# Cross attention on one core: output projections in the bank of the turned rows and queries, and new orders on four engines

### What is the reference?

```python
def _L0_xattn_ref(queries, keys, values, Wq, bq, Wk, bk, Wv, bv, Wo, bo):
    N_HEADS, HEAD_DIM = 16, 16
    ...
    q = (queries @ Wq + bq).reshape(B, L, N_HEADS, HEAD_DIM).transpose(0, 2, 1, 3)
    k = (keys @ Wk + bk).reshape(B, S, N_HEADS, HEAD_DIM).transpose(0, 2, 1, 3)
    v = (values @ Wv + bv).reshape(B, S, N_HEADS, HEAD_DIM).transpose(0, 2, 1, 3)
    scores = jnp.einsum('bhld,bhsd->bhls', q, k) * HEAD_DIM ** (-0.5)
    weights = jax.nn.softmax(scores, axis=-1)
    out = jnp.einsum('bhls,bhsd->bhld', weights, v)
    out = out.transpose(0, 2, 1, 3).reshape(B, L, 256)
    return out @ Wo + bo

x = x + _L0_attn_ref(_layernorm(x), ...)
x = x + _L0_xattn_ref(_layernorm(x), ctx_1024, ctx_1024, ...)
x = x + _L0_ffn_ref(_layernorm(x), ...)
```

### Which lines change?

The output projection no longer writes bank 2 of `psE` (`psC`) but one half of `psA` for each row, so it waits until the queries have been read from `psA` (`q_done`), and the next rows are turned only when the residual additions have read the projections (`x2_done`). The scores no longer wait for the residual additions, and the projection no longer for the exponentials. The scores' function is split in two, `scores` and `subtract_maxima`. For the second row the two halves of the rough scores are made in the other order. The order of the operations in the loop is another one on TensorE, VectorE, ScalarE and GpSimd. No operation is added or taken away, and none has another shape.

```diff
--- before.py
+++ after.py
@@ -576,7 +576,7 @@
         psO = ps("a_psO", [P, 512])
         psM = ps("a_psM", [P, 2, 512])
         psE = ps("a_psE", [P, 4, 512])
-        psK, psV, psC = psE[:, 0], psE[:, 1], psE[:, 2]
+        psK, psV = psE[:, 0], psE[:, 1]
 
         ctx_dma = [sem("a_ctx_even"), sem("a_ctx_odd")]
         dve_tally = sem("a_dve_tally")
@@ -712,16 +712,16 @@
             def body(i, parity, on):
                 if on(1):
                     rstd_of(i + 1)
-                if on(-2):
-                    route(i - 2)
-                if on(-1):
-                    join(i - 1, 1)
-                if on(1):
-                    narrow_queries(i + 1, 1 - parity)
                     narrow_keys(i + 1, 1 - parity)
                     bias_out(i + 1)
                 if on(-3):
                     rstd3_of(i - 3)
+                if on(-1):
+                    join(i - 1, 1)
+                if on(-2):
+                    route(i - 2)
+                if on(1):
+                    narrow_queries(i + 1, 1 - parity)
                 if on(0):
                     join(i, 0)
             run_skewed(eng, units, LEAD, TAIL, body, DRAIN)
@@ -793,27 +793,26 @@
                 last.then_inc(parts_done, 1)
 
             def body(i, parity, on):
-                other = 1 - parity
                 if on(1):
                     norm_of(i + 1)
+                if on(0):
+                    values(i, parity)
+                    maxima_turned(i, 0)
+                if on(1):
+                    keys(i + 1, 1 - parity)
+                    rows_turned(i + 1)
                 if on(-1):
                     parts_of(i - 1, 1)
-                if on(1):
-                    rows_turned(i + 1)
                 if on(0):
                     weights(i, 0, 0)
                     weights(i, 0, 1)
                 if on(1):
-                    queries(i + 1, other)
-                    keys(i + 1, other)
+                    queries(i + 1, 1 - parity)
                 if on(0):
                     maxima_turned(i, 1)
                     parts_of(i, 0)
                     weights(i, 1, 0)
                     weights(i, 1, 1)
-                if on(1):
-                    values(i + 1, other)
-                    maxima_turned(i + 1, 0)
             run_skewed(eng, units, LEAD, TAIL, body, DRAIN)
 
         @block.vector
@@ -847,7 +846,7 @@
 
             def maxima(u, r, pair):
 
-                eng.wait_ge(max_ps, u * 4 + r * 2 + pair + 1)
+                eng.wait_ge(max_ps, u * 4 + r * 2 + (1 if pair == r else 2))
                 need(eng, nmaxT_ps, u * 2 + r)
                 out = nmax[:, 64 * pair:64 * pair + 64].rearrange("p (q c) -> p q c", c=32)[:, :, 0:4]
                 eng.tensor_reduce(out, psM[:].rearrange("p q (k s) -> p q k s", k=4), AX.X, ALU.max, negate=True).then_inc(nmax_done, 1)
@@ -872,7 +871,7 @@
                 eng.wait_ge(wo_ps, u * 2 + r + 1)
                 eng.wait_ge(bo_done, u + 1)
                 row = x_all[:, u * 2 + r, :]
-                eng.tensor_tensor(row, psC[:, 0:D], row, ALU.add).then_inc(x2_done, 1)
+                eng.tensor_tensor(row, psA[:, r * D:(r + 1) * D], row, ALU.add).then_inc(x2_done, 1)
 
             def stats3_of(u):
 
@@ -904,34 +903,35 @@
             def body(i, parity, on):
                 if on(1):
                     stats_of(i + 1)
+                if on(-2):
+                    residual(i - 2, 0)
                 if on(0):
                     maxima(i, 0, 0)
                 if on(1):
                     mean_of(i + 1)
+                if on(-3):
+                    dot_of(i - 3)
                 if on(0):
                     maxima(i, 0, 1)
-                if on(-1):
-                    turned_round(i - 1, 0)
-                    normalise(i - 1, 0)
                 if on(-2):
                     residual(i - 2, 1)
-                if on(0):
-                    maxima(i, 1, 0)
-                if on(-3):
-                    mean3_of(i - 3)
+                if on(-1):
+                    turned_round(i - 1, 0)
                 if on(-2):
                     stats3_of(i - 2)
-                if on(-3):
-                    keep_of(i - 3)
+                if on(-1):
+                    normalise(i - 1, 0)
                 if on(0):
                     maxima(i, 1, 1)
+                    maxima(i, 1, 0)
+                if on(-2):
+                    mean3_of(i - 2)
                 if on(-1):
                     turned_round(i - 1, 1)
+                if on(-2):
+                    keep_of(i - 2)
+                if on(-1):
                     normalise(i - 1, 1)
-                if on(-2):
-                    dot_of(i - 2)
-                if on(-1):
-                    residual(i - 1, 0)
             run_skewed(eng, units, LEAD, TAIL, body, DRAIN)
 
         @block.tensor
@@ -945,6 +945,7 @@
             def turn_rows(u):
                 eng.wait_ge(hn_done, u + 1)
                 need(eng, q_done, u)
+                need(eng, x2_done, 2 * (u - 3) + 2)
                 for ch in range(DC):
                     for r in range(2):
                         last = eng.transpose(psA[:, (ch * 2 + r) * P:(ch * 2 + r + 1) * P], hn[:, r, ch * P:(ch + 1) * P], ident[:])
@@ -960,7 +961,8 @@
 
             def keys(u, parity):
                 eng.wait_ge(ctx_dma[parity], (u - parity) * 8 + 16)
-                need(eng, p_done, 4 * (u - 1) + 1)
+                need(eng, k_done, u)
+                need(eng, p_done, 4 * (u - 2) + 3)
                 for m in range(DC):
                     for ch in range(DC):
                         last = eng.matmul(psK[:, m * 2 * P:(m + 1) * 2 * P], w_k[:, ch, m * P:(m + 1) * P], cT[:, parity, ch],
@@ -977,7 +979,7 @@
             def rough_scores(u, parity, r, pair):
                 eng.wait_ge(k_bf_done, u + 1)
                 eng.wait_ge(q_bf_done, u + 1)
-                if pair == 0:
+                if pair == r:
                     need(eng, nmaxT_done, u * 2 + r)
                 else:
                     eng.wait_ge(nmax_done, u * 4 + r * 2 + 1)
@@ -996,20 +998,19 @@
 
             def scores(u, parity, r):
                 eng.wait_ge(q_done, u + 1)
+                eng.wait_ge(k_done, up_to(u + 2, units))
                 if r == 0:
+                    eng.wait_ge(v_done, u + 1)
                     need(eng, p_done, 4 * u)
-                    eng.wait_ge(k_done, u + 1)
-                    eng.wait_ge(v_done, u + 1)
-                    need(eng, x2_done, 2 * (u - 1))
                 else:
-                    need(eng, p_done, 4 * u + 2)
-                    eng.wait_ge(k_done, up_to(u + 2, units))
-                    need(eng, x2_done, 2 * (u - 1) + 1)
+                    eng.wait_ge(p_done, 4 * u + 2)
                 for ch in range(DC):
                     for q in range(4):
                         rows = slice(32 * q, 32 * q + 32)
                         eng.matmul(psE[:, q, ch * 2 * P:(ch + 1) * 2 * P], kT[rows, parity, ch, r, :], qz[rows, parity, :, ch, r, :],
                                    start=ch == 0, stop=False, skip_group_check=True)
+
+            def subtract_maxima(u, r):
                 eng.wait_ge(nmaxT_done, u * 2 + r + 1)
                 for k in range(4):
                     for q in range(4):
@@ -1033,42 +1034,42 @@
 
             def project_out(u, r):
                 eng.wait_ge(oT_done, u * 2 + r + 1)
-                eng.wait_ge(p_done, up_to(4 * (u + 1) + 2 * r + 2, 4 * units))
+                eng.wait_ge(q_done, up_to(u + 3, units))
                 need(eng, x2_done, u * 2 + r)
                 for ch in range(DC):
-                    last = eng.matmul(psC[:, 0:D], oT[:, r, ch, :], w_o[:, ch, :], start=ch == 0, stop=ch == DC - 1)
+                    last = eng.matmul(psA[:, r * D:(r + 1) * D], oT[:, r, ch, :], w_o[:, ch, :], start=ch == 0, stop=ch == DC - 1)
                 last.then_inc(wo_ps, 1)
 
             def body(i, parity, on):
-                other = 1 - parity
-                if on(1):
+                if on(1):
+                    keys(i + 1, 1 - parity)
                     turn_rows(i + 1)
                 if on(0):
+                    rough_scores(i, parity, 1, 1)
+                if on(-1):
+                    weigh(i - 1, 1 - parity, 1)
+                if on(0):
                     scores(i, parity, 0)
-                    rough_scores(i, parity, 1, 1)
+                    subtract_maxima(i, 0)
+                    rough_scores(i, parity, 1, 0)
                 if on(1):
                     queries(i + 1)
-                    keys(i + 1, other)
                 if on(0):
                     turn_maxima(i, 1)
+                    weigh(i, parity, 0)
+                    scores(i, parity, 1)
                 if on(-1):
                     project_out(i - 1, 0)
-                if on(0):
-                    weigh(i, parity, 0)
-                if on(1):
```

(80 more changed lines are left out.)

### What did one profiled run look like?

How to read it: one execution, slowest core, us unless ns; L and a number is a source line. 1 busy time by engine, 2 the same in 40 slices (tenths; PEclk the granted TensorE clock), 3 DMA queues, 4 the chain that set the end, 5 groups by cost and what they waited for, 6 DMA issues and landing times. The chain is left out here.

```text
span 1743.0 us, 73682 instructions
## 1 busy us (share of the span) xinstructions
PE 1569.7 (90%) x27833; PEld 1278.7 (73%) x27833; DVE 1394.2 (80%) x2886; ACT 1191.6 (68%) x2617; POOL 879.3 (50%) x1810
## 2 busy tenths in 40 slices
PE   6999999996999999999999999999999837999997
PEld 5888888884777777777777777777777624888886
DVE  5999999983889899999999989899999844655552
ACT  3666666653887777777777777777777731666663
POOL 4666666652455555555656555656555534111111
PEclk9999999996999999999999999999999965999998
DMA  5540000000011101111101111100111133022121
GB/s 154 159 122 0 0 0 0 0 1 19 20 39 38 36 26 34 36 36 36 36 28 33 36 36 36 36 29 31 36 36 36 30 123 103 33 83 81 67 77 58
DMA packets 70989, 79.46 MB, mean 46 GB/s; under 512 B 7985, under 2 KB 61042, under 8 KB 70898
## 3 DMA queue, kind: packets, MB, share of 16 engines
q1 hardware_dynamic: 69362, 74.05, 13.5%
q0 software_dynamic: 1536, 4.10, 0.7%
HBM read 42.34 MB, written 35.92 MB: 45 GB/s over the span
## 5 line engine op out<-in xcount | busy, mean ns | idle before, releaser
L853 DVE TENSOR_REDUCE a_nmax<-a_psM 128x8 bf16<-128x1024 f32 x256 | 311.2, 1215 | 71.7 <-PE a_psM L989 71.7
L782 ACT ACTIVATE a_pT<-a_psE 128x1024 f32<-128x1024 f32 x256 | 248.1, 1021 | 44.7 <-PE a_psE L1017 38.3
L792 ACT ACTIVATE a_parts<-a_psO,a_half_rows 128x256 f32<-128x256 f32 x512 | 200.5, 474 | 79.9 <-PE a_psO L1029 77.6
L860 DVE RECIPROCAL a_rden<-a_parts 128x256 f32<-128x256 f32 x128 | 222.7, 1740 | 5.2 <-POOL a_parts L695 5.1
L684 POOL TENSOR_SCALAR a_qz_bf<-a_qz 128x1024 bf16<-128x1024 f32 x64 | 67.1, 1048 | 238.5 <-ACT a_qz L752 217.4
L695 POOL TENSOR_TENSOR a_parts<-a_parts 128x512 f32<-128x512 f32 x128 | 162.7, 1271 | 26.8 <-ACT a_parts L792 26.8
L709 POOL TENSOR_TENSOR a_prod<-x_rows,a_router 128x512 f32<-128x512 f32 x64 | 81.4, 1272 | 145.0 <-DVE x_rows L875 145.0
L340 DVE TENSOR_TENSOR g_X<-g_X,g_fac 128x256 f32<-128x256 f32 (+1 forms) x384 | 153.6, 400 | 0.8
L1011 PE MATMUL a_psE<-a_qz,a_kT 32*128 32x256 f32 x2048 | 147.7, 401 | 5.7 <-DVE x_rows L875 1.6
L974 PE MATMUL a_psE<-a_w_v,a_cT 128*128 128x256 f32 x512 | 128.7, 395 | 25.6 <-ACT a_pT L782 25.6
L1039 PE MATMUL a_psE<-a_w_o,a_oT 128*128 128x256 f32 x512 | 141.3, 399 | 7.2 <-DVE x_rows L875 5.1
(11 more groups left out here) (206 smaller groups left out, 3691.8 us busy)
## 6 DMA issues: line engine op xcount, KB each, us to landing
x_store<-x_rows SPq DMA_DIRECT2D x64, 260.0 KB, 2.8
x_rows<-in_x SPq DMA_DIRECT2D x64, 256.0 KB, 2.8
a_cT<-in_ctx_turned SPq DMA_DIRECT2D x64, 256.0 KB, 2.6
out_x<-x_rows SPq DMA_DIRECT2D x16, 1024.0 KB, 4.4
f_w<-in_L_ffn_w SPq DMA_DIRECT2D x2, 1024.0 KB, 11.9
f_work<-scratch_idx SPq DMA_DIRECT2D x1, 768.0 KB, 7.3
a_w_q<-in_L_xattn_Wq SPq DMA_DIRECT2D x1, 256.0 KB, 3.2
a_w_k<-in_L_xattn_Wk SPq DMA_DIRECT2D x1, 256.0 KB, 3.9
```

The costliest lines, as they stand in the source:

```text
L782: eng.activation(pT[:, r, 2 * pair:2 * pair + 2], psE[:, 2 * pair:2 * pair + 2].rearrange("p q (k t) -> p q k t", k=4), ACT.Exp).then_inc( ...
L792: last = eng.activation(parts[:, odd, what], psO[:, odd * 2 * P:(odd + 1) * 2 * P], ACT.Copy, scale=half_rows[:, half:half + 1])
L853: eng.tensor_reduce(out, psM[:].rearrange("p q (k s) -> p q k s", k=4), AX.X, ALU.max, negate=True).then_inc(nmax_done, 1)
L860: eng.reciprocal(rden[:], parts[:, 0, 1]).then_inc(rden_done, 1)
```

### How fast was the old version?

| what | before |
|---|---|
| time, median of three runs | 1732.76 us (1732.6 to 1734.94) |
| the profiled execution, its own time | 1744.78 us |
| span of the profile | 1743.0 us |
| mean granted clock of TensorE | 0.959 |
| TensorE busy over the span | 1569.7 us, 90% |
| VectorE busy | 1394.2 us, 80% |
| ScalarE busy | 1191.6 us, 68% |
| GpSimd busy | 879.3 us, 50% |

### Did it help?

Change in run time: -0.41%.

| | before | changed |
|---|---|---|
| median of 20 runs each | 1733.97 us | 1726.74 us |
| ratio, with its 95% interval | | 0.9959 (0.9944 to 0.9973) |
| loop unit, mean | 15.37 us | 15.36 us |
| first to last score matmul of the attention | 976.4 us | 968.8 us |

The account below looks back on a forecast made before the run. VectorE was taken to become the bound: 13.9 us work, 0.33 and about 0.4 us waits, 0.15 us allowance, 14.8 us a unit. Saving 0.57 us over about 60 units, 34 us, gives 1699 us, range 1670 to 1727.

Parts of the forecast that it names:

- A unit takes 15.37 us, and TensorE and VectorE wait on each other: Cross attention before the change: TensorE 14.2 and VectorE 13.9 us busy a unit, handing rough scores through one tile.
- TensorE's waits for the narrowed keys and the maxima mostly go: TensorE in the attention loop: waits of 0.35 us a unit for narrowed keys and 0.32 us for maxima should mostly go.
- VectorE becomes the bound with 13.9 us of work and 0.75 us of waits it can't avoid, 14.65 us: VectorE per unit: 13.9 us work, 0.33 us between reciprocal and shuffle, about 0.4 us between second-row maxima.
- 0.15 us for the single parts tile, which couples ScalarE to VectorE's normalise: Allowance for ScalarE and VectorE's normalise sharing one parts tile: 0.15 us, making 14.8 us a unit.
- 34 us over 60 units, all on the path: Steady attention loop: 0.57 us saved in each of about 60 units, all shortening the kernel, 1733 to 1699 us.
- The way to the other side, a second meeting of normalise and narrowing: Another VectorE-GpSimd meeting, 0.9 us, plus 0.3 us for queries' eviction: 16.0 us a unit, about 1771 us; slower 0.09.

### Why was the prediction wrong?

The main cause: VectorE was taken as the bound, and the time was held instead by a ring through all four engines, with two small operations in the wrong place on GpSimd, the engine with the most idle time. In the changed kernel the join of the second row's parts stands behind the third rstd (two small operations for the third block's layernorm), and starts 0.64 us after ScalarE has the parts ready (809.10 to 809.74 us); VectorE's reciprocal starts when the join ends, and from there an unbroken chain leads over normalise, residual addition and maxima back to TensorE's rough scores, and over values, keys and weighing to the next parts. One turn is 15.23 us. With the rstd alone moved into GpSimd's idle time the kernel took 1700.8 us, 0.9836 of the kernel before, where the change as made is at 0.9959: the difference, 0.0123 times 1734 us, is 21 of the 28 us by which the forecast was off. That the measured time still lies 0.3 us inside the stated range of 1670 to 1727 us is luck and owes nothing to the mechanism.

The steps one by one:

- **A unit takes 15.37 us, and TensorE and VectorE wait on each other.** Right. What was not drawn from it is that a wait that is taken away between two of them uncovers the next.
- **TensorE's waits for the narrowed keys and the maxima mostly go.** Right as such: 6.9 us in 300 us for the keys went, and so did the 6.2 us that its matmuls waited for maxima (their loads still waited 6.4 us). But TensorE got another wait, 12.4 us for the residual addition that reads the bank which rows, queries and projections now share. That one costs nothing: with the addition put earlier it vanished, 12.0 us of waiting for maxima came in its place, and the time stayed at 1727.1 us.
- **VectorE becomes the bound with 13.9 us of work and 0.75 us of waits it can't avoid, 14.65 us.** This is the step that failed, twice. The work was 13.1 us, because the normalise no longer met GpSimd's narrowing (0.41 us, where the mean had been 0.85 us). And the waits were over 2 us a unit: 23.0 us in 300 us for rough scores and 13.9 us for joined parts, besides the shuffle's 6.5 us. For the wait between the second row's two maxima 0.4 us had been allowed; it was 1.09 us in the turn read from the timeline, because on TensorE the two groups of rough scores lie 2.5 us apart (806.06 and 808.58 us), with weighing and scores between them. VectorE is not the bound of a unit of 15.36 us.
- **0.15 us for the single parts tile, which couples ScalarE to VectorE's normalise.** The tile was the right one: ScalarE waited 29.9 us in 300 us for the normalise, and the way from there over the exponentials to TensorE's values is as long as the one over the maxima. But the other direction, from ScalarE's parts over GpSimd's join to VectorE's reciprocal, was left out. The join started 0.64 us after the parts' end, and 0.08 us after it with the rstd out of its way. Of these 0.56 us a unit gained 0.36 us (15.36 to 15.00 us), since TensorE's rough scores then waited about 0.35 us for the narrowed queries.
- **34 us over 60 units, all on the path.** The mean of a loop unit moved by 0.01 us. In the two profiled executions the attention's scores were 7.6 us nearer together from first to last, nearly all of it outside the steady units, and 4.7 us of it at the end of the attention; the kernel gained 7 us. These two executions differ by 14.9 us in all, twice the medians' difference, so the match is a rough one.
- **One term was missing: TensorE's jump.** The new order puts the loop's start right behind a small matmul of 0.22 us that turns maxima, which were done only 0.26 us before its load, and every second unit took 15.50 us in place of 15.21 us, with 0.42 us of idle time ahead of the keys' loads. With the loop cut behind the keys instead, and the same order of work, all units took 15.21 us, and the kernel took 1714.3 us, 0.9925 of before. The Trainium skill, "Runtime: NRT & Kernel Launch", section "Instruction fetch mechanics", says that a taken branch out of the fetched window forces a fetch before execution goes on; the trace agrees as far as the idle time goes, and no run here shows that it is a fetch.
- **The way to the other side, a second meeting of normalise and narrowing.** It did not come; there was none at all. Instead the copy just ahead of the normalise ran into the narrowing and took 0.70 to 0.80 us, where it takes 0.16 us with the rstd early. The Trainium skill, "SBUF — State Buffer", section "SBUF: two separate sides", says that GpSimd shares a port pair with an operation of VectorE that runs in a 2-port perf mode, or that has two SBUF inputs while GpSimd reads SBUF, and that the pair is an exclusive lock, taken by whichever starts first for its whole instruction. The trace agrees: the normalise takes 0.41 us alone and took 1.30 us when the narrowing was ahead.

What the two parts of the change are worth: with only the projections moved to the other bank, and all old orders kept, the kernel took 1724.2 us, 0.9951 of before (0.9926 to 0.9976), as much as the whole change. It gains 0.17 us a unit (15.37 to 15.20 us). By its trace this comes from the scores, which no longer stand behind the residual addition and start 0.13 us after the rough scores' start in place of 0.47 us; no run has this link alone. The new orders took away some waits and VectorE's meetings with GpSimd, and paid for them with the late join and the jump. Taken by itself, the late join is worth 21 us and the jump 6 us (0.9959 less 0.9925, times 1734 us; the two intervals overlap, and the unit's 0.15 us are the firmer sign). The two cures were not run together, and they need not just add up: with the rstd moved away, units with the jump took 15.27 us and units without it 14.74 us, 0.53 us apart in place of 0.29 us.

### What carries over to other kernels?

When two nearly full engines hand work to each other, don't take the fuller one's work as the new floor: follow one result all the way round, engine by engine, and add up starts, not durations. On that ring an engine that is half idle matters through what it does just ahead of the one operation that is waited for; small upkeep work belongs where that engine idles. It must not come too late either: with the join put ahead of the rstd, VectorE had to wait for the rstd before it could overwrite the values that the rstd reads, and this stood ahead of its reciprocal, so nothing was won (1726.9 us). After a reordering, compare units one by one: where every second one is longer in a loop of two, look at what stands at the jump.

### What did the runs show of the hardware?

- VectorE's two-input operation and GpSimd's narrowing lengthen each other, whichever comes first: before the change the normalise took 1.30 us when it began 0.02 us after a narrowing. With the third rstd early it took 0.42 us when it began 0.07 us ahead of one, and the narrowing took 1.26 us (1.24 to 1.34 us in that kernel, 1.04 us in the changed one). A copy of 4 values a partition, which takes 0.16 us there, was held to 0.80 us by a narrowing in the changed kernel.
- Units with a jump of TensorE's loop in them were 0.29 us longer (15.50 against 15.21 us) when a matmul of 0.22 us stood right ahead of it, 0.53 us longer (15.27 against 14.74 us) with the same order and the third rstd early, and not longer at all (15.21 us in every unit) when the keys' matmuls, 1.95 us, stood ahead of it.
